# A length-512 convolution in a level's loop, computed as three half-length products by parity, with a new order of the head and of the change of level

### What is the reference?

```python
def _layer(x, style, w, b, mw, mb, typ):
    s = style @ mw.T + mb
    weight = SCALE * w * s[:, None, :, None]
    demod = lax.rsqrt(jnp.sum(weight * weight, axis=(2, 3)) + EPS)
    weight = weight * demod[:, :, None, None]
    if typ == 'same':
        out = jax.vmap(_conv_same)(x, weight) + b[None, :, None]
    elif typ == 'upsample':
        out = jax.vmap(_conv_up)(x, weight.transpose(0, 2, 1, 3)) + b[None, :, None]
        out = _blur(out, 2.0 * blur_k, (1, 1))
    elif typ == 'downsample':
        xb = _blur(x, blur_k, (2, 2))
        out = jax.vmap(_conv_down)(xb, weight) + b[None, :, None]
    return out
...
# level 0's feed-forward
scores = xf @ Wr.T
top_vals, top_idx = jax.lax.top_k(scores, TOPK)
gates = jax.nn.softmax(top_vals, axis=-1)
h = jnp.einsum('nd,krd->nkr', xf, A)
out = jnp.einsum('nkr,kdr->nd', h * G[:, :, None], B)
```

### What does the change do?

In iterations 1 to 13 of level 0's loop (`middle_pair`) the composite convolution of a sample is no longer four taps over 512 columns. With even and odd positions of the data apart, the even outputs and the odd outputs each are two-tap sums that share products of a filter sum with the odd data: one product of two summed filters (`sum_hi`, `sum_lo`) with `ODD`, and two products of plain filters with differences of the data (`LEFT`, `RIGHT`), each of two taps over 256 columns. So a sample takes 18 matmuls (3 products x 2 taps x 3) of 256 columns instead of 12 of 512. ScalarE evicts the first layer by parity into a tile `data` in SBUF, VectorE makes the differences, both split them into hi and lo, the filters are first made whole in `whole` and their sums formed, and after the products ScalarE scales the shared one (`act_middle`) and VectorE adds it to both others (`dve_join`). The other pairs of level 0 and all of level 1 keep `pe_cond`. Level 1's first inputs, whose memory the new tiles share, are loaded after the loop's last convolution. In the head some of VectorE's table work is put in another order, and at the change of level the last two nibble steps come later.

```diff
S.pads_ready = sem("pads_ready")
+        S.data_pads, S.differences = sem("data_pads"), sem("differences")
+        S.middle_done, S.middle_scaled = sem("middle_done"), sem("middle_scaled")
         S.blank_ready = sem("blank_ready")
...
-            b.x_hi, b.x_lo = [T(f"x_hi{a}", [P, H + 1]) for a in range(2)], [T(f"x_lo{a}", [P, H + 1]) for a in range(2)]
+            b.x_hi, b.x_lo, b.data = [None] * 2, [None] * 2, [None] * 2
+            for a in range(2):
+                with ExitStack() as stage:
+                    b.data[a] = tensor(stage, f"data{a}", [P, DATA], F32)
+                b.x_hi[a], b.x_lo[a] = T(f"x_hi{a}", [P, H + 1]), T(f"x_lo{a}", [P, H + 1])
+                T(f"x_room{a}", [P, DATA - 2 * (H + 1)])
             b.h_hi, b.h_lo = [T(f"h_hi{a}", [P, H + 3]) for a in range(2)], [T(f"h_lo{a}", [P, H + 3]) for a in range(2)]
...
                 setup_down(stage, 1, set1)
+            with ExitStack() as stage:
+                b.whole = tensor(stage, "whole", [P, E_PAIRS + 2, 2, P], F32)
             b.v_hi, b.v_lo = T("v_hi", [P, DOWN_PAIRS, 2, C]), T("v_lo", [P, DOWN_PAIRS, 2, C])
...
+        HALF = H // 2
+        SPAN = HALF + 1
+        LEFT, ODD, RIGHT, EVEN = 0, SPAN, 2 * SPAN, 3 * SPAN
+        DATA = EVEN + SPAN + 1
+
         def level_buffers(conv, L):
...
             b.x_hi, b.x_lo, b.h_hi, b.h_lo = conv.x_hi, conv.x_lo, conv.h_hi, conv.h_lo
+            b.data, b.whole = conv.data, conv.whole
             b.v_hi, b.v_lo, b.r_hi, b.r_lo, b.e_hi, b.e_lo = conv.v_hi, conv.v_lo, conv.r_hi, conv.r_lo, conv.e_hi, conv.e_lo
...
                                  scale=at(demod_tab[:, LAYERS - 1, :], c, a, bufs)).then_inc(S.cond_out, 1)
+
+        def dve_data_pads(v, c, a, bufs):
+            data = bufs.data[a]
+            v.wait_ge(S.layer1_done, 2 * c + a + 1)
+            nc.vector.memset(data[:, EVEN:EVEN + SPAN + 1:SPAN], 0.0)
+            nc.vector.memset(data[0:C, ODD + HALF:ODD + HALF + 1], 0.0)
+            nc.vector.memset(data[C:P, ODD:ODD + 1], 0.0).then_inc(S.data_pads, 1)
+
+        def act_layer1_parity(act, c, a, bufs):
+            act.wait_ge(S.layer1_done, 2 * c + a + 1)
+            act.nop(nofuse=True)
+            data = bufs.data[a]
+            for rows, parity, first in ((slice(0, C), 1, EVEN + 1), (slice(0, C), 0, ODD), (slice(C, P), 0, EVEN + 1), (slice(C, P), 1, ODD + 1)):
+                last = nc.scalar.activation(data[rows, first:first + HALF], conv_ps[a][rows, parity:H:2], ACT.Identity,
+                                            bias=at(bias1, c, a, bufs)[rows], scale=at(scale1, c, a, bufs)[rows])
+            last.then_inc(S.layer1_scaled, 1)
+
+        def dve_differences(v, c, a, bufs):
+            data = bufs.data[a]
+            odd = data[:, ODD:ODD + SPAN]
+            v.wait_ge(S.data_pads, 2 * c + a - 3)
+            v.wait_ge(S.layer1_scaled, 2 * c + a + 1)
+            nc.vector.tensor_tensor(data[:, LEFT:LEFT + SPAN], data[:, EVEN:EVEN + SPAN], odd, ALU.subtract)
+            nc.vector.tensor_tensor(data[:, RIGHT:RIGHT + SPAN], data[:, EVEN + 1:EVEN + 1 + SPAN], odd, ALU.subtract).then_inc(S.differences, 1)
+
+        def act_parity_hi(act, c, a, bufs):
+            act.wait_ge(S.differences, 2 * c + a - 3)
+            data = bufs.data[a]
+            nc.scalar.activation(bufs.h_hi[a][:, 0:RIGHT], data[:, 0:RIGHT], ACT.Identity)
+            nc.scalar.activation(bufs.right_hi[a][:, :], data[:, RIGHT:EVEN], ACT.Identity).then_inc(S.layer1_hi, 1)
+
+        def dve_parity_lo(v, c, a, bufs):
+            v.wait_ge(S.layer1_hi, 2 * c + a + 1)
+            data = bufs.data[a]
+            low(bufs.h_lo[a][:, 0:RIGHT], data[:, 0:RIGHT], bufs.h_hi[a][:, 0:RIGHT])
+            low(bufs.right_lo[a][:, :], data[:, RIGHT:EVEN], bufs.right_hi[a][:, :]).then_inc(S.layer1_ready, 1)
+
+        def act_fold2_whole(act, c, bufs):
+            act.wait_ge(S.fold2_done, c + 1)
+            act.nop(nofuse=True)
+            flat = lambda ap: ap.rearrange("p q a m -> p (q a) m")
+            blocks = fold_ps[1][:, :].rearrange("p (q o) -> p q o", o=C)
+            whole = bufs.whole
+            nc.scalar.activation(flat(whole[:, 0:E_PAIRS, :, 0:C]), blocks, ACT.Identity)
+            nc.scalar.activation(flat(whole[0:C, 0:E_PAIRS, :, C:P]), blocks[C:P, :, :], ACT.Identity)
+            nc.scalar.activation(flat(whole[C:P, 0:E_PAIRS - 1, :, C:P]), blocks[0:C, 2:2 * E_PAIRS, :], ACT.Identity)
+            nc.scalar.activation(whole[C:P, E_PAIRS - 1, :, C:P], bufs.e_hi[C:P, E_PAIRS - 1, :, C:P].bitcast(F32), ACT.Identity).then_inc(S.fold2_hi, 1)
+
+        def dve_filter_sums(v, c, bufs):
+            v.wait_ge(S.fold2_hi, 2 * c + 1)
+            flat = lambda ap: ap.rearrange("p q a m -> p q (a m)")
+            whole = bufs.whole
+            nc.vector.tensor_tensor(flat(whole[:, E_PAIRS:E_PAIRS + 2, :, :]), flat(whole[:, 0:E_PAIRS:2, :, :]), flat(whole[:, 1:E_PAIRS:2, :, :]),
+                                    ALU.add).then_inc(S.fold2_lo, 1)
+
+        def act_filters(act, c, bufs):
+            act.wait_ge(S.fold2_hi, 2 * c + 1)
+            act.wait_ge(S.cond_done, 2 * c)
+            act.nop(nofuse=True)
+            flat = lambda ap: ap.rearrange("p q a m -> p (q a m)")
+            nc.scalar.activation(flat(bufs.e_hi[:, :, :, :]), flat(bufs.whole[:, 0:E_PAIRS, :, :]), ACT.Identity)
+            act.wait_ge(S.fold2_lo, c + 1)
+            nc.scalar.activation(flat(bufs.sum_hi[:, :, :, :]), flat(bufs.whole[:, E_PAIRS:E_PAIRS + 2, :, :]), ACT.Identity).then_inc(S.fold2_hi, 1)
+
+        def dve_filters(v, c, bufs):
+            v.wait_ge(S.fold2_hi, 2 * c + 2)
+            flat = lambda ap: ap.rearrange("p q a m -> p (q a m)")
+            low(flat(bufs.e_lo[:, :, :, :]), flat(bufs.whole[:, 0:E_PAIRS, :, :]), flat(bufs.e_hi[:, :, :, :]))
+            low(flat(bufs.sum_lo[:, :, :, :]), flat(bufs.whole[:, E_PAIRS:E_PAIRS + 2, :, :]), flat(bufs.sum_hi[:, :, :, :])).then_inc(S.fold2_ready, 1)
+
+        def pe_three(pe, c, a, bufs):
+            if a == 0:
+                pe.wait_ge(S.fold2_hi, 2 * c + 2)
+                pe.wait_ge(S.fold2_ready, c + 1)
+            pe.wait_ge(S.layer1_ready, 2 * c + a + 1)
+            cut = lambda w, first: (lambda u: w[a][:, first + u:first + u + HALF])
+            part = lambda out, filters, hi, lo, data_hi, data_lo: products(out, filters, tiles(hi[:, :, a, :]),
+                                                                                     tiles(lo[:, :, a, :]), data_hi, data_lo)
+            part(fold_ps[a][:, 0:HALF], (1, 0), bufs.sum_hi, bufs.sum_lo, cut(bufs.h_hi, ODD), cut(bufs.h_lo, ODD)).then_inc(S.middle_done, 1)
+            part(conv_ps[a][:, 0:HALF], (3, 1), bufs.e_hi, bufs.e_lo, cut(bufs.h_hi, LEFT), cut(bufs.h_lo, LEFT))
+            part(conv_ps[a][:, HALF:H], (2, 0), bufs.e_hi, bufs.e_lo, cut(bufs.right_hi, 0), cut(bufs.right_lo, 0)).then_inc(S.cond_done, 1)
+
+        def act_middle(act, c, a, bufs):
+            act.wait_ge(S.middle_done, 2 * c + a - 3)
+            act.nop(nofuse=True)
+            nc.scalar.activation(bufs.data[a][:, 0:HALF], fold_ps[a][:, 0:HALF], ACT.Identity, bias=at(bias4, c, a, bufs),
+                                 scale=at(demod_tab[:, LAYERS - 1, :], c, a, bufs)).then_inc(S.middle_scaled, 1)
+
+        def dve_join(v, c, a, bufs):
+            v.wait_ge(S.cond_done, 2 * c + a + 1)
+            v.wait_ge(S.middle_scaled, 2 * c + a + 1)
+            v.nop(nofuse=True)
+            nc.vector.scalar_tensor_tensor(out=bufs.cond[:, a, :].rearrange("p (t two) -> p two t", two=2), in0=conv_ps[a][:, :].rearrange("p (two t) -> p two t", two=2),
+                                           scalar=at(demod_tab[:, LAYERS - 1, :], c, a, bufs), in1=bufs.data[a][:, 0:HALF].unsqueeze(1).broadcast_to([P, 2, HALF]),
+                                           op0=ALU.mult, op1=ALU.add).then_inc(S.cond_out, 1)
...
         buf0.xt_hi, buf0.xt_lo = buf0.xt[:, :, 0, :], buf0.xt[:, :, 1, :]
+        with ExitStack() as stage:
+            R = lambda n, s: tensor(stage, n, s, F32R)
+            buf0.sum_hi, buf0.sum_lo = R("sum_hi", [P, 2, 2, P]), R("sum_lo", [P, 2, 2, P])
+            buf0.right_hi, buf0.right_lo = [R(f"right_hi{a}", [P, SPAN]) for a in range(2)], [R(f"right_lo{a}", [P, SPAN]) for a in range(2)]
         setup_inputs(level0, 1, set1)
...
                 sp.dma_start(b_raw[:, k, :], t["adapter_out"][:, k, :]).then_inc(S.b_loaded[k], 16)
+            with sp.Fori(1, NPAIR - 1) as i:
+                sp.wait_ge(S.xin_split, 2 * i + 2)
+                sp_load(sp, i + 1, True)
+
+            sp.wait_ge(S.cond_done, 2 * (NPAIR - 1))
             first_loads(sp, 1, set1)
...
             sp.dma_start(set1.cols[:, :], t["L1_cols"]).then_inc(S.cols_loaded, 16)
-            with sp.Fori(1, NPAIR - 1) as i:
-                sp.wait_ge(S.xin_split, 2 * i + 2)
-                sp_load(sp, i + 1, True)
-
             sp.wait_ge(S.xin_split, 2 * NPAIR)
...
+            def middle_pair(i):
```

(96 more changed lines are left out.)

### What did one profiled run look like?

One profiled execution on the slowest core, in us unless ns is written; L12 is line 12 of the kernel. 1 busy time (PEld: TensorE's weight loads), 2 busy tenths in 40 slices (PEclk: granted clock), 3 DMA queues, 4 the chain that ended last, 5 costly groups with the idle time before them and its releaser, 6 DMA issues.

```text
span 921.2 us, 14634 instructions
## 1 busy us (share of the span) xinstructions
PE 912.5 (99%) x5018; PEld 825.1 (90%) x5018; DVE 490.0 (53%) x1080; ACT 410.1 (45%) x764; POOL 89.8 (10%) x113
## 2 busy tenths in 40 slices
PE   9999999999999999999999999999999999999998
PEld 7889889899899899898898998988999999999998
DVE  7885434344345245254343455487566556666555
ACT  5853423423333244243234234387555565655540
POOL 0000000000000000000000030311211121111121
PEclk9999999999999999999999999999999999999999
DMA  8701101101101001011012011334222221122111
GB/s 292 271 2 69 68 23 46 67 12 57 46 23 68 31 38 68 23 46 68 23 46 68 18 63 47 63 94 137 69 76 86 91 91 68 68 76 84 69 69 69
DMA packets 33132, 64.29 MB, mean 70 GB/s; under 512 B 11728, under 2 KB 14032, under 8 KB 33104
## 3 DMA queue, kind: packets, MB, share of 16 engines
q1 hardware_dynamic: 24032, 30.90, 11.1%
q0 software_dynamic: 9072, 33.03, 9.6%
HBM read 47.14 MB, written 16.78 MB: 69 GB/s over the span
## 4 chain that ended last, share of the span: by engine, by line
PE 94%; DVE 3%; ACT 1%; issue 1%; ACTq 0%; DVEq 0%
PE conv_ps L182 9%; PE conv_ps L184 9%; PE conv_ps L183 9%; PE fold_ps L713 6%; PE prod_ps L912 6%; PE prod_ps L914 6%; PE prod_ps L913 6%; PE prod_ps L879 5%; PE prod_ps L881 5%; PE prod_ps L880 5%; PE prod_ps L988 4%; PE prod_ps L987 4%; PE fold_ps L678 3%; PE turn_ps L833 3%; PE turn_ps L880 2%; PE turn_ps L881 2%
## 5 line engine op out<-in xcount | busy, mean ns | idle before, releaser
L182 PE MATMUL conv_ps<-h_hi,e_hi 128*128 128x512 f32 x256 | 102.9, 402 | 2.7 <-DVE h_lo L168 2.0
L168 DVE TENSOR_TENSOR h_lo<-conv_ps,h_hi 64x512 fp32r<-64x512 f32 x128 | 88.2, 689 | 29.5 <-ACT h_hi L786 28.2
L184 PE MATMUL conv_ps<-h_hi,e_lo 128*128 128x512 f32 x256 | 101.2, 395 | 0.0
L183 PE MATMUL conv_ps<-h_lo,e_hi 128*128 128x512 f32 x256 | 101.2, 395 | 0.0
L806 ACT ACTIVATE cond<-conv_ps,bias,demod_tab 128x510 f32<-128x510 f32 x64 | 49.9, 779 | 105.8 <-PE conv_ps L184 103.7
L912 PE MATMUL prod_ps<-b_hi,xt 128*128 128x512 f32 x240 | 93.5, 389 | 0.0
L913 PE MATMUL prod_ps<-b_lo,xt 128*128 128x512 f32 x240 | 93.4, 389 | 0.0
L914 PE MATMUL prod_ps<-b_hi,xt 128*128 128x512 f32 x240 | 93.4, 389 | 0.0
L881 PE MATMUL prod_ps<-a_hi,xt 128*128 128x384 f32 x240 | 81.1, 338 | 0.0
L879 PE MATMUL prod_ps<-a_hi,xt 128*128 128x384 f32 x240 | 81.1, 338 | 0.0
L880 PE MATMUL prod_ps<-a_lo,xt 128*128 128x384 f32 x240 | 81.0, 338 | 0.0
(11 more groups left out here) (274 smaller groups left out, 2148.5 us busy)
## 6 DMA issues: line engine op xcount, KB each, us to landing
x_in<-in_x SPq DMA_DIRECT2D x64, 128.0 KB, 2.7
res<-in_x POOLq DMA_DIRECT2D x16, 512.0 KB, 3.5
x_after_first<-res POOLq DMA_DIRECT2D x16, 512.0 KB, 2.9
x_in<-x_after_first SPq DMA_DIRECT2D x64, 128.0 KB, 2.7
res<-x_after_first POOLq DMA_DIRECT2D x16, 512.0 KB, 3.5
out_x<-res POOLq DMA_DIRECT2D x15, 512.0 KB, 2.9
a_raw<-in_adapter_in SPq DMA_DIRECT2D x8, 544.0 KB, 8.5
b_raw<-in_adapter_out SPq DMA_DIRECT2D x8, 512.0 KB, 8.6
```

Source lines behind the costliest of these rows:

```text
L168: return nc.vector.tensor_tensor(out, whole, hi.bitcast(F32), ALU.subtract)
L182: nc.tensor.matmul(out, hi(w), moving_hi(i), start=(i == 0), stop=False)
L183: nc.tensor.matmul(out, hi(w), moving_lo(i), start=False, stop=False)
L184: last = nc.tensor.matmul(out, lo(w), moving_hi(i), start=False, stop=(i == n - 1))
```

### How long did it take before?

| | before |
|---|---|
| median of 3 runs | 922.22 us |
| profiled execution's own time | 922.85 us |
| its span | 921.2 us |
| PE busy | 912.5 us (99%), 5018 matmuls |
| PEld (weight load) busy | 825.1 us (90%) |
| DVE busy | 490.0 us (53%) |
| ACT busy | 410.1 us (45%) |
| chain that ended last | PE 94%, DVE 3%, ACT 1%, issue 1% |
| granted TensorE clock | 1.00 in every stretch, 0:921.2 |

### Faster or slower?

Run time went down by 1.6%.

The changed kernel took 907.77 us (median of 4 runs, 907.32 to 908.05) against 922.44 us of the kernel before on the same chip: ratio 0.9835, 95% interval 0.9823 to 0.9848. It is faster by 14.7 us, inside the range, where 19.4 us had been forecast. The profiled execution took 907.6 us with a span of 906.1 us.

A forecast was written before the change was run, and what follows sets the result against it. TensorE was taken to bound the loop, busy 99% of the span; 1.46 us off each of 13 iterations (19.0 us) plus 0.5 us from head and change of level gave 902.8 us, range 900 to 908.

The forecast's parts named there:

- a quarter fewer columns would shorten the time though there are half again as many matmuls: Level 0 loop's convolutions: 36 matmuls of 256 columns replace 24 of 512, 4.19 us for 5.65 us, 1.46 us off each iteration.
- the added work of VectorE and ScalarE would stay hidden: Loop iterations: new filter work takes 6.4 us of 7.7 us available, about 1.3 us slack; gated values keep a few tenths.
- The rival that was named: Loop: VectorE's queue makes filters or gates over 1.6 us late; 3 us late gives about 942 us; slower had chance 0.03.
- the price of one 256-column matmul: Loop's convolutions: 0.114 us each, from the second fold's 1.71 us for 15; 36 take 4.10 us, plus 0.09 us restart.
- all else stays as it is: Matmuls the change doesn't touch: the forecast held no term for a changed pace or moved tiles.
- The head and the change of level: Outside the loop: few microseconds of TensorE idle time to win or lose, given 0.5 us of gain.

### Why the direction and the mechanism were right, and the size was too large

**Main cause of the 14.7 us.** TensorE has the next matmul waiting nearly all the time (99% busy before and after, 96% of the last chain after), so its time is the sum of the distances between starts. In 13 iterations of level 0's loop two composite convolutions take 4.42 us as 36 matmuls of 256 columns in place of 5.65 us as 24 of 512. With the old loop and all the rest of the change the kernel took 923.65 us, no faster than before (922.92 us beside it). In that kernel an iteration takes 35.83 us against 34.62 us with the new loop: 1.21 us each, 15.8 us in 13. That is more than the whole gain; the rest of the change wins 1.6 to 2.0 us with the new orders and loses 2 to 3 us with the places of tiles (both below).

**That a quarter fewer columns would shorten the time though there are half again as many matmuls** was forecast, and held: 512 columns cost 0.227 us (the adapter output, 10.88 us for 48) to 0.235 us (the first layer, 1.41 us for 6) and 256 columns 0.114 us (the second fold, 1.71 us for 15) to 0.120 us, each with new weights. Half the columns take half the time, so loading the weights doesn't set the pace of the short ones. The Trainium skill, page "TensorE: Matmul & The Clock Gate", section "Back-to-back issue gap", gives columns / 2.4 + 2.5 ns for an isolated matmul at the high clock; by it 5.18 us for 24 of 512 columns less 3.93 us for 36 of 256, 1.25 us an iteration, would be saved, as an estimate. The trace, with the full clock granted in the loop, shows 1.23 us for the convolutions. Each single distance is longer in the trace than by that formula, and the difference agrees. The same section of the Trainium skill gives about 131 ns at 512 columns for a sustained stream of weight loads and matmuls; these fp32r matmuls disagree, they stand 227 ns apart or more.

**That the added work of VectorE and ScalarE would stay hidden** was forecast with 1.3 us of slack for the filters, and held: they are ready 1.77 us before TensorE wants them, and the gated values' low parts 0.49 us before. TensorE is busy for all 450.06 us of the loop. The rival that was named, a VectorE queue that brings filters or gates late, didn't happen.

**The first step that missed: the price of one 256-column matmul.** It was taken as 0.114 us from the second fold, 1.71 us for 15, so that the convolutions would take 4.19 us with the restart behind the turn. They take 4.42 us, 0.120 us each. That is 0.23 us an iteration, 3.0 us of the 19.0 us forecast for the loop. A closer row was there: the same convolution's 512-column matmuls stood 2.78 us / 12 = 0.232 us apart, while those of the adapter output stand 10.88 us / 48 = 0.227 us apart. The convolution's matmuls carry 5 to 6 ns more than others each, in both widths, and there are 12 more of them. Why they carry it stays open: reading both taps at the same columns (which leaves the shift between taps out of the sum) left them at 4.37 us, moving the tiles by 64 bytes back left them at 4.41 us, and one empty instruction in the loop or ahead of it changed no iteration.

**The second step that missed: that all else stays as it is.** This term stood at nothing in the forecast. Two spare tiles that the change adds move nearly every later tile up by 64 bytes, and matmuls that the change doesn't touch became slower: the second fold takes 1.79 us in every iteration, where it took 1.77 and 1.71 us in turn. With the spare tiles taken out and nothing else changed the kernel took 904.69 us, not 907.77 us (ratios to the kernel before 0.9802 and 0.9835, intervals 0.9789 to 0.9816 and 0.9823 to 0.9848). By the starts in the traces the 3.5 us of span are 1.9 us in the loop, 1.2 us behind it and 0.4 us ahead of it. The 0.4 us ahead can't be put down to the tiles: 0.3 us of it is there by 20 us, and the granted clock went another way in that stretch (from 8 to 10 us it was 0.50, the 1.2 GHz level, with the tiles moved back, and 1.00 in the change as made). The old loop with the moved tiles shows the same 1.79 us, so it isn't the new loop's work that disturbs the fold. Which tiles must lie how against each other stays open.

**The head and the change of level** were given 0.5 us. The head gave 1.2 us up to the loop's start, 1.1 us of it idle time of TensorE (3.80 to 2.70 us), and what lies behind the loop lost 0.8 us. With the tiles moved back the two stand at 1.6 us won and 0.4 us won, so the loss behind the loop is the tiles' too. With 0.4 us of the head left open for the clock, the new orders are worth 1.6 to 2.0 us. No run took them out alone, and which of the reordered steps bring them wasn't tried.

**The sum, in us of span.** Forecast: 19.5 us off. The convolutions' price takes back 3.0 us, and the tiles' places 3.1 us in the loop and behind it. The new orders give some 1.1 us more than was counted (1.2 and 0.4 us in place of 0.5 us). The loop gives 0.6 us more, since the iteration that was read was a quick one: six of 13 took 35.82 us in place of 35.69 us. That leaves 15.1 us, and the span fell by 15.1 us (the median time by 14.7 us). That the time came inside the range owes something to luck: without the 1.7 us that nobody had counted it would have been some 909.5 us, over the range's 908.

### What carries over to other kernels?

Where TensorE never waits, price a matmul with the help of the distance between starts of the same operands in another width, and not by another stage's matmuls of the right width alone: a few ns for each matmul are several us in a loop when their number rises. Read more than one iteration first, since two forms can take turns. When a change adds or drops a tile, look for untouched matmuls that changed their pace: moving tiles by a few dozen bytes cost here a fifth of what the change had gained, and taking out a spare tile gave it back.

### What did the runs show of the hardware that was not expected?

- The place of tiles in SBUF changes the pace of TensorE. The 15 matmuls of 256 columns of the second fold took 1.79 us with their moving data and all tiles behind it 64 bytes higher and their weights in place, and 1.71 us with the old places, also when data and weights both lay 32 bytes higher; the kernel took 907.77, 904.69 and 904.19 us.
- A loop's iterations can take turns with no change of work: 35.82 and 35.69 us before, and 34.62 us each, or 34.47 us each with the tiles moved back, with the new loop. With the old loop, the tiles 64 bytes higher and the new orders the turns were gone (35.83 us each). What makes them is open.
- With new weights for each, matmuls of 256 columns start 0.114 us apart, half of the 0.227 us at 512 columns. Neither an empty instruction (907.44 and 907.99 us) nor the start column of the moving data (907.52 us) changed the kernel's time beside 907.77 us.
